# Second attention of a two-layer vision tower: the weighted sum of a pair of heads is issued one pair later, and one picking matmul per V tile

### What does this kernel compute?

```python
def _L1_attn_ref(x, Wq, Wkv, Wo, bo, rel_emb):
    ...
    h, d = (HEADS, DIM_HEAD)        # 8 heads of 64
    q = x @ Wq
    kv = x @ Wkv
    k, v = jnp.split(kv, 2, axis=-1)
    ...
    sim = jnp.einsum('bhid,bhjd->bhij', q, k)
    ...
    sim = sim + bias
    sim = jnp.where(causal_mask, -jnp.finfo(sim.dtype).max, sim)
    attn = jax.nn.softmax(sim, axis=-1)
    out = jnp.einsum('bhij,bhjd->bhid', attn, v)
    out = out.transpose(0, 2, 1, 3).reshape(b, n, h * d)
    return out @ Wo + bo
...
h = h + _L1_attn_ref(_layernorm(h, axis=-1), ...)
```

### Which lines change?

The weighted sum of pair `c` is issued by TensorE in the next pair's turn, behind that pair's transposes; `pt` gets a second set of tiles, used in turn, and the sum of the last pair of an image falls into the next image. ScalarE and VectorE take the high and low part of the sum's output later in their turn as well, behind the copies of the transposed probabilities (VectorE: behind the normalising). The low part of the class token's V row is put at rows 32 to 39 of the tile that holds the high part in rows 0 to 7, and the picking matrix has -1 in both places, so that one matmul subtracts both. The matrix of signs is made by VectorE instead of GpSimd, one memset goes, and the normalised rows have one buffer instead of two.

```diff
-        och = sb("och", [P, INNER], F32R, scope=scope)
-        ocl = sb("ocl", [P, INNER], F32R, scope=scope)
+        ocr = sb("ocr", [P, INNER], F32R, scope=scope)
+        LOW_AT = 32
...
-        xn2 = [sb(f"xn2_{i}", [P, TPB, D], scope=scope) for i in range(2)]
+        xn2 = sb("xn2", [P, TPB, D], scope=scope)
...
-        pt = [sb(f"pt_{i}", [P, 3 * P], scope=scope) for i in range(2)]
+        pt = [[sb(f"pt_{i}{j}", [P, 3 * P], scope=scope) for j in range(2)] for i in range(2)]
...
@@ GpSimd @@
-                nc.gpsimd.tensor_scalar(minus[:, :], ident[:, 0:B], -1.0, None, ALU.mult).then_inc(g["minus"], 1)
-                nc.gpsimd.memset(och[:, :].bitcast(F32), 0.0).then_inc(g["oc_zero"], 1)
-                nc.gpsimd.memset(ocl[:, :].bitcast(F32), 0.0).then_inc(g["oc_zero"], 1)
+                nc.gpsimd.memset(ocr[:, :].bitcast(F32), 0.0).then_inc(g["oc_zero"], 1)
...
@@ VectorE @@
-                    if not (first and c == 0):
-                        dve.wait_ge(s["pv"], H1 * b + h)
-                    nc.vector.tensor_copy(pt[0][:, :], bank[3][:, 0:3 * P]).then_inc(s["pt_even"], 1)
+                    if not (first and c < 2):
+                        dve.wait_ge(s["pv"], H1 * b + h - 2)
+                    nc.vector.tensor_copy(pt[0][c % 2][:, :], bank[3][:, 0:3 * P]).then_inc(s["pt_even"], 1)
...
+                nc.vector.tensor_scalar(minus[:, :], ident[:, 0:B], -1.0, None, ALU.mult).then_inc(g["minus"], 1)
+                dve.wait_ge(g["minus"], 1)
+                lows = slice(LOW_AT, LOW_AT + B)
+                nc.vector.tensor_scalar(minus[lows, :], ident[lows, lows], -1.0, None, ALU.mult).then_inc(g["minus"], 1)
...
-                        if c:
-                            out_low(b, slot, c - 1)
-                        elif not first:
-                            out_low(b - 1, 1 - slot, KI - 1)
                         if c == 0 and not last:
-                            if not first:
-                                dve.wait_ge(s["x2t_ps"], b)
+                            dve.wait_ge(s["x2t_ps"], b + 1)
                             norm2(b + 1, 1 - slot)
...
                             normalise(b + 1, 1 - slot, 0)
+                        if c:
+                            out_low(b, slot, c - 1)
+                        elif not first:
+                            out_low(b - 1, 1 - slot, KI - 1)
                         if c == 0:
                             even_unit(b, slot, 6)
...
@@ ScalarE @@
-                        if c:
-                            out_high(b, slot, c - 1)
-                        elif not first:
-                            out_high(b - 1, 1 - slot, KI - 1)
                         if c + 1 < KI:
                             exponents(b, slot, c + 1, first)
...
                         turned_odd(b, c, first)
+                        if c:
+                            out_high(b, slot, c - 1)
+                        elif not first:
+                            out_high(b - 1, 1 - slot, KI - 1)
                         if c == 0:
                             odd_unit(b, slot, 7)
...
@@ TensorE @@
-                        nc.tensor.matmul(kvbank[:, u % 2, :], pick[slot][:, :], ocl[:, :], start=False, stop=False)
-                        ins = nc.tensor.matmul(kvbank[:, u % 2, :], pick[slot][:, :], och[:, :], start=False, stop=True)
+                        ins = nc.tensor.matmul(kvbank[:, u % 2, :], pick[slot][:, :], ocr[:, :], start=False, stop=True)
...
-                    if not (first and c < 2):
-                        pe.wait_ge(s["ot"], KI * b + c - 1)
+                    if not (first and c == 0):
+                        pe.wait_ge(s["ot"], KI * b + c)
...
                         turn_probs(b, c, first)
+                        if first and c == 1:
+                            pe.wait_ge(g["hcls"], 1)
+                        if c:
+                            weighted(b, slot, c - 1, first)
+                        elif not first:
+                            weighted(b - 1, 1 - slot, KI - 1, False)
                         if c == 0:
                             unit(b, slot, 6, False)
                             unit(b, slot, 7, False)
...
-                        if first and c == 0:
-                            pe.wait_ge(g["hcls"], 1)
-                        weighted(b, slot, c, first)
...
                 per_image(pe, image)
+                weighted(B - 1, (B - 1) % 2, KI - 1, False)
                 pe.wait_ge(s["h_done"], B - 1)
                 project(B - 1, (B - 1) % 2)
```

More of the change, by code:

```diff
@@ L1432, in deviations @@
                     nc.gpsimd.tensor_tensor(rstd2[:, t0:t1], var2[:, t0:t1], nh2[:, t0:t1], ALU.pow).then_inc(g["rstd"], 1)
-                pool.wait_ge(g["minus"], 1)
+                pool.wait_ge(g["minus"], 2)
                 picked(0, minus[:, 0:1])
@@ L1483, in norm2 @@
                         at = bass.ds(b * TPB + t, 1)
-                        ins = nc.vector.tensor_scalar(xn2[slot][:, t, :], hrow[:, at, :].rearrange("p o d -> p (o d)"),
+                        ins = nc.vector.tensor_scalar(xn2[:, t, :], hrow[:, at, :].rearrange("p o d -> p (o d)"),
                                                       mv2[:, at, 0:1].rearrange("p o d -> p (o d)"), rstd2[:, at], ALU.subtract, ALU.mult)
@@ L1573, in _ @@
                 dve.wait_ge(g["och"], 1)
-                dve.wait_ge(g["oc_zero"], 2)
-                low_part(nc.vector, oc[:, :], och[0:B, :], ocl[0:B, :]).then_inc(g["ocl"], 1)
+                low_part(nc.vector, oc[:, :], ocr[0:B, :], ocr[LOW_AT:LOW_AT + B, :]).then_inc(g["ocl"], 1)
                 even_unit(0, 0, 2)
@@ L1684, in turned_odd @@
                     act.wait_ge(s["pt_ps"], H1 * b + h + 1)
-                    if not (first and c == 0):
-                        act.wait_ge(s["pv"], H1 * b + h - 1)
-                    nc.scalar.copy(pt[1][:, :], bank[4][:, 0:3 * P]).then_inc(s["pt_odd"], 1)
+                    if not (first and c < 2):
+                        act.wait_ge(s["pv"], H1 * b + h - 3)
+                    nc.scalar.copy(pt[1][c % 2][:, :], bank[4][:, 0:3 * P]).then_inc(s["pt_odd"], 1)
                 def out_high(b, slot, c):
@@ L1703, in _ @@
                 act.wait_ge(g["oc_zero"], 1)
-                high(nc.scalar, bank[3][0:B, :], och[0:B, :]).then_inc(g["och"], 1)
+                high(nc.scalar, bank[3][0:B, :], ocr[0:B, :]).then_inc(g["och"], 1)
                 odd_unit(0, 0, 3)
@@ L1750, in turn_rows @@
                         for t in range(TPB):
-                            ins = nc.tensor.transpose(bank[0][:, ROWS * k + P * t:ROWS * k + P * t + P], xn2[slot][:, t, P * k:P * k + P], ident)
+                            ins = nc.tensor.transpose(bank[0][:, ROWS * k + P * t:ROWS * k + P * t + P], xn2[:, t, P * k:P * k + P], ident)
                     ins.then_inc(s["x2t_ps"], 1)
@@ L1809, in weighted @@
                         cols = slice(P * c + HD1 * i, P * c + HD1 * i + HD1)
-                        nc.tensor.matmul(attended(c)[rows, :], vrow[slot][:, 0, cols], pt[i][:, 0:ROWS], start=True, stop=False)
+                        nc.tensor.matmul(attended(c)[rows, :], vrow[slot][:, 0, cols], pt[i][c % 2][:, 0:ROWS], start=True, stop=False)
                     for i in range(2):
@@ L1813, in weighted @@
                         cols = slice(P * c + HD1 * i, P * c + HD1 * i + HD1)
-                        nc.tensor.matmul(attended(c)[rows, P:ROWS], vrow[slot][:, 1, cols], pt[i][:, ROWS:ROWS + P], start=False, stop=True).then_inc(s["pv"], 1)
+                        nc.tensor.matmul(attended(c)[rows, P:ROWS], vrow[slot][:, 1, cols], pt[i][c % 2][:, ROWS:ROWS + P], start=False, stop=True).then_inc(s["pv"], 1)
                 def project(b, slot):
```

### What does the profiler show before the change?

How to read it: one execution, slowest core, us unless ns; L and a number is a source line. 1 busy time by engine, 2 the same in 40 slices (tenths; PEclk the granted TensorE clock), 3 DMA queues, 4 the chain that set the end, 5 groups by cost and what they waited for, 6 DMA issues and landing times. The chain is left out here.

```text
span 832.4 us, 11785 instructions
## 1 busy us (share of the span) xinstructions
PE 639.7 (77%) x3738; PEld 511.9 (61%) x3738; DVE 506.4 (61%) x1454; ACT 287.7 (35%) x664; POOL 217.4 (26%) x191
## 2 busy tenths in 40 slices
PE   0253699899764059999995386899999977999997
PEld 0021456666533048888885255788877856988786
DVE  4986456555323025544556387676777673799796
ACT  0000011111121024544443152565555553466563
POOL 1023334444213604455552731100001030000000
PEclk9995799989775559999998599899999997799999
DMA  8004700000000294434343210000000000000001
GB/s 290 16 0 159 252 1 2 0 0 0 0 1 20 82 262 151 141 134 133 133 146 120 64 39 1 2 1 1 0 0 0 0 2 1 1 0 26 14 14 51
DMA packets 34061, 46.98 MB, mean 56 GB/s; under 512 B 4066, under 2 KB 27316, under 8 KB 33896
## 3 DMA queue, kind: packets, MB, share of 16 engines
q1 hardware_dynamic: 32424, 42.31, 15.6%
q0 software_dynamic: 1600, 4.21, 1.6%
HBM read 34.89 MB, written 9.50 MB: 53 GB/s over the span
## 5 line engine op out<-in xcount | busy, mean ns | idle before, releaser
L1678 ACT ACTIVATE prob<-sx,low 128x129 f32<-128x129 f32 (+1 forms) x128 | 56.8, 446 | 49.5 <-DVE low L1506 49.5
L2141 PE MATMUL bank<-w,yt 128*128 128x256 f32 x256 | 60.3, 380 | 0.9 <-DVE yt L2008 0.7
L1506 DVE CUSTOM_DVE_ANT_0 sx<-bank,toeplitz 128x129 f32<-128x129 f32 (+1 forms) x128 | 38.3, 356 | 27.7 <-issue 19.0
L222 POOL TENSOR_TENSOR w1l<-w,w1h 128x2048 fp32r<-128x2048 f32 x7 | 32.6, 4651 | 85.5 <-ACT w1h L219 85.5
L227 PE MATMUL bank<-w2h,htl 128*108 128x256 f32 x192 | 54.3, 283 | 0.0
L228 PE MATMUL bank<-w2l,hth 128*108 128x256 f32 x192 | 53.8, 280 | 0.0
L229 PE MATMUL bank<-w2h,hth 128*108 128x256 f32 x192 | 53.8, 280 | 0.0
L2141 PEld LDWEIGHTS bank<-w,yt 128*128 128x128 f32 x256 | 47.8, 189 | 9.2 <-DVE yt L2008 2.3
L1200 ACT ACTIVATE hraw<-kvbank,b1t 128x324 f32<-128x324 f32 x64 | 34.0, 532 | 51.8 <-PE kvbank L229 42.9
L227 PE MATMUL kvbank<-xeh,w1l 128*128 128x324 f32 x128 | 43.3, 338 | 3.2 <-DVE xel L222 1.9
L219 DVE CAST hth<-hraw 128x324 fp32r<-128x324 f32 x64 | 36.2, 574 | 10.7 <-ACT hraw L1200 9.3
(11 more groups left out here) (403 smaller groups left out, 1892.5 us busy)
## 6 DMA issues: line engine op xcount, KB each, us to landing
w<-in_L_ffn_W SPq DMA_DIRECT2D x16, 1024.0 KB, 9.1
xe<-expert_in SPq DMA_DIRECT2D x8, 324.0 KB
expert_in<-zrow SPq DMA_DIRECT2D x10, 256.0 KB
xrow<-in_x SPq DMA_DIRECT2D x2, 1024.0 KB, 7.9
xrow<-hrow SPq DMA_DIRECT2D x4, 512.0 KB
w<-in_L_ffn_w SPq DMA_DIRECT2D x2, 1024.0 KB, 7.9
out<-xrow SPq DMA_DIRECT2D x8, 256.0 KB
expert_out<-ys SPq DMA_DIRECT2D x8, 216.0 KB
```

The lines of the kernel that those rows point to most:

```text
L222: return engine.tensor_tensor(to, x, of.bitcast(F32), ALU.subtract)
L1506: ins = nc.vector.tensor_tensor_reduce(sx[i][:, at:at + n], bank[1 + i][:, at:at + n], toeplitz[:, h, at:at + n], -0.125, 3e38, ALU.add, A ...
L1678: ins = nc.scalar.activation(prob[:, h, at:at + n], sx[i][:, at:at + n], ACT.Exp, bias=low[:, i, t:t + 1], scale=-1.0, accum_out=total[slo ...
L2141: ins = nc.tensor.matmul(bank[2 + t][:, 0:D], yt[p % 2][:, m, P * t:P * t + P], w2[:, m, :], start=False, stop=(m == KF - 1))
```

### How fast was the old version?

| what | value |
| --- | --- |
| time, median of 3 executions (lowest to highest) | 832.37 us (832.2 to 836.75) |
| profiled execution, its own time / its span | 834.25 us / 832.4 us |
| busy over the span: TensorE / VectorE / ScalarE / GpSimd | 77% / 61% / 35% / 26% |
| first image, 478 to 506 us: TensorE / VectorE busy of 28.00 us | 22.08 / 23.85 us |
| a middle image, 580 to 605 us: TensorE / VectorE busy of 25.00 us | 24.50 / 17.84 us |
| the end of the stage with the last image, 655 to 685 us: TensorE / VectorE busy of 30.00 us | 24.44 / 23.52 us |
| TensorE idle ahead of weighted sums in the last image, until `pt` was copied | 0.66, 1.46 and 2.79 us |
| TensorE idle ahead of the last output projection, until VectorE's low part | 4.84 us |

### What happened to the run time?

Run time went up by 0.59%.

The changed kernel takes 837.55 us in the median of five executions (837.0 to 839.92) against 832.37 us before: a ratio of 1.0059 with a 95% interval of 1.0038 to 1.008, 0.6% slower. Forecast were 827.3 us and a range of 823.0 to 830.5.

What follows compares the result with a forecast made beforehand. TensorE, busy 24.47 of 25.00 us, was taken to bound the middle of the second attention. Gains of 3.1 + 0.0 + 0.7 + 1 = about 5 us gave 827.3 us, 0.6% faster, between 823.0 and 830.5.

Steps and rivals of the forecast that it cites:

- the shift by a pair is near zero: Middle images, second attention: 3.6 us gained from waits for copied probabilities, 3.6 us lost as scores wait; 0.0 us together.
- TensorE sets the pace, so what leaves its stream counts: Middle of the second attention: TensorE busy 24.47 of 25.00 us, so removing 16 picking matmuls gains about 3.1 us.
- The wait for the copied probabilities goes, 0.6 us per image: Ahead of the weighted sum: the wait goes in one pair per image and partly another, 3.6 us in six images.
- 0.5 us behind unit 7 and 0.1 us behind unit 9 come back: Scores behind these units wait for their copies once the weighted sum has moved: 3.6 us lost in six images.
- The way to slower: Scores behind units 7 and 9 wait 1 us per image for late copies, last weighted sum trails final image: 834.5 us.
- The start, 0.7 us: One memset and the product for the signs leave GpSimd ahead of the deviation VectorE waits for: about 0.7 us gained.
- The last image, "1 us gained": Last image: waits for copies partly move to the next wait of VectorE's chain, counted as 1 us gained.

### Why was the prediction wrong?

**The main cause.** The kernel became slower because the weighted sum, in its old place, covered copies that the next work waits for; one pair later it covers nothing that needs cover. The step of the prediction that failed is "the shift by a pair is near zero". In a middle image three starts come later. The scores behind units 6 and 7 (the last two projected tiles that they read) start 0.66 us later than before: the two units take 2.37 us with the step to what follows, instead of 1.71. The scores behind the transposes of the next image's rows start 0.28 us later (0.81 us instead of 0.53), and the next image's first unit 0.42 us (1.28 instead of 0.86), because the low part of its rows is not ready. Another 0.64 us is a fourth change of matmul form in each of four turns; this term is added up from the timelines, and no run took it away without other waits coming or going. Against these 2.0 us stand 1.14 us of savings (about 0.65 us of waits for the copied probabilities, the rest picking matmuls), and 24.54 us per image instead of 23.69 is the balance. Over the two profiled executions that is 4.2 us in five middle images; the last image lost 2.0 us, the first between 0.3 and 2.0 us, and the start won 1.1 us.

With the sums of pairs 0 and 1 and their output steps put back in their own turn, 23.16 us per image and 829.34 us were measured against 832.91 us for the kernel before, while one picking matmul without the shift gave 832.06 us. So it is the shift that costs, and the net loss lies in the turns of these two pairs; the other two keep their extra change of form and still win.

**"TensorE sets the pace, so what leaves its stream counts": wrong.** The prediction took 97.9% busy as the sign of the limit and counted 3.1 us for the 16 picking matmuls. With these matmuls removed and nothing shifted, a middle image stayed at 23.68 us: the 0.23 us saved per V tile became waits for ScalarE. The loop through scores, exponentials and copies was as long as TensorE's work, so both had to become shorter. The busy share did not tell the limit: it was 23.18 us of 23.68, and then 22.87 of the same 23.68. The Trainium skill says in "Perfetto Trace Analysis", Identifying the Most-Contended Engine, that the busy share of matmuls is not a good measure of how close a kernel is to roofline, since pipelined instructions look smaller in the trace. The share was a poor measure here too; that pipelining is why, no run here shows.

**"The wait for the copied probabilities goes, 0.6 us per image": right.** Behind unit 2 (the next image's third tile) the step to the next work fell from 0.70 to 0.21 us, and behind the first V tile from 0.48 to 0.32 us: about 0.65 us. In the shifted kernel the picking matmuls do pay, 0.23 us in each of two V tiles, as ScalarE's loop no longer holds the sum.

**"0.5 us behind unit 7 and 0.1 us behind unit 9 come back": mechanism right, too small, and one wait missed.** They were 0.66 and 0.28 us. The prediction let the scores follow 0.75 us behind the start of the unit's last matmul; it was 0.92 to 0.95 us. In the turn read, the copy started 0.31 us behind that start and took 0.37 us, as counted; from its end to the scores it was another 0.27 us, where 0.06 us had been allowed. Not seen at all were the third wait, for the low part of the next image's rows (0.42 us), and the extra change of form (0.64 us). So a shift that was called near zero lost about 1.3 us per image before the matmuls that it set free.

**The way to slower, "the new wait grows to 1 us because ScalarE and VectorE copy late", 834.5 us: near in size, wrong in reason.** ScalarE was not late: it had been idle 0.98 us when it took up the copy of unit 7. The bare latency of one copy was enough. VectorE's copy came last where the sum was moved once more, ahead of the transposes (840.27 us) or right behind the next scores (840.42 us), and for the scores behind the row transposes where the sum of pair 0 alone was put back (831.76 us). The trailing last sum cost nothing that shows: with the sums of pairs 0 and 1 put back it still trailed, and the last image took what it had taken before.

**The start, 0.7 us: too small.** From VectorE's last copy of the expert layer to its first work with the deviation, the normalising of the class token, it is 15.87 us instead of 16.95, 1.1 us less.

**The last image, "1 us gained": wrong sign.** It lost 2.0 us. VectorE's low part of the output now stands between the normalising and the feed-forward layer's statistics and waited 0.79 us for ScalarE's high part, which follows the sum: from normalising to statistics it was 2.20 us instead of 0.93. With the sums and output steps of pairs 0 and 1 put back, the last image took 17.45 us, as before the change (17.44), and 19.46 us with them moved. The first image, where little was expected either way, lost 2.0 us as well, of which 1.76 us is one output projection (4.72 us instead of 2.96) in a stretch whose granted clock was 0.54 in the mean, near the lower level of 1.2 GHz (0.69 before the change); ahead of it TensorE had waited 6.09 us for a copy, 5.39 us before the change. Whether the change brings that stretch about stays open, since the first image took between 57.4 and 60.5 us in the kernels run here.

### What carries over to other kernels?

Before work is moved out of an engine's stream to get rid of the wait ahead of it, look at what it covers behind it: which copy the next instruction needs, and how long it takes from the last matmul to that copy's end and on to the next matmul (0.92 to 0.95 us here). Move only the pieces that wait more than they cover; here two of four, and the kernel became 0.4% faster (829.34 us against 832.91) instead of 0.6% slower. A busy share of 98% does not show that an engine sets the pace: remove a little of its work alone and see whether the period falls.

### What was not expected of the hardware?

A change of the matmul's form, between 128*128, 128*64 and 64*128 in the profile's rows, leaves TensorE's weight loads idle for 0.17 us behind transposes and weighted sums, for 0.13 us from a unit to the scores and for 0.33 us behind the scores, and the order of the same matmuls decides how many there are: transposes took 0.75 us with the step to a weighted sum, and 0.58 us with the step to a unit, in the kernel before and also in the changed kernel once the sum had been moved right behind the scores. The Trainium skill says in "TensorEngine Tiling (Array Packing)", Key Properties, that a change of tiling mode, and not of the tile alone, drains the engine. The gaps agree with that; that it is a drain, and that these forms are such modes, no run here shows.
